# A decayed-neighbour sum with layer norm on one core: four whole-chunk residual products in the products' array mode for sixteen small ones, an earlier last count, and one shared Sqrt step

## The chip, the cores and the metric

One core of a Trainium2 chip runs the whole kernel. The metric is the device time of one execution in microseconds; three runs of the kernel before gave 189.25, 189.58 and 189.69, median 189.58.

## What is computed

The adjacency matrix `adj` is 4096 x 4096 fp32 (0 or 1), the node features `x` 4096 x 64, the weight 64 x 64, the bias 64. Each row sums its last 100 neighbours, the nearest to the row's end with weight 1, each earlier one with half the weight of the next. The result is added to `x` and normalised over the 64 features:

```python
support = input @ weight
mask = (adj != 0).astype(support.dtype)
rank = jnp.cumsum(mask, axis=1)
deg = rank[:, -1:]
k = jnp.minimum(deg, float(MAX_NEIGH))      # 100
pos = rank - (deg - k)
w = mask * jnp.where(pos > 0, DECAY ** (k - pos), 0.0)   # 0.5
out = w @ support + bias
x = _layernorm(x + out, axis=-1)            # (x - mean) / sqrt(var + 1e-5)
```

## The kernel before

**Tiling.** The host hands over `adj` transposed, in blocks of 127 columns by 1024 rows of the graph. The 4096 rows are four chunks (`CH`) of 1024, the 4096 columns 33 blocks; a pair (block, chunk) is one step, 132 in all (`STEPS`). A step's tile has 128 partitions (127 columns and one carry) by 1024 rows. Blocks go from the last column to the first, since the weight of a neighbour depends on how many come after it. `_schedule` (line 6) fixes the order of the steps: twelve rounds of chunks 0, 1, 2, 3, then ten of 0, 1, 0, 2, 3 (steps 48 to 97), so that chunk 0 is done at step 98, then the rest; the last steps of chunks 1, 2 and 3 are 129, 130 and 131.

**A step goes through the engines so.** SyncE (SP) issues the adjacency in pieces of 4 steps (2 and 1 at both ends, 2048, 1024 or 512 KB) into a ring of 20 step slots (line 200), waiting before a piece until its slots have been marked. VectorE (DVE) turns each pair of steps into bf16 marks (`mark`, line 428), and then copies the carry row of the same chunk's previous step, out of the weights, into each (`carry`, line 436). TensorE multiplies the marks by a constant matrix (`count`, line 290: 4 matmuls of 512 columns, bf16), which gives for each neighbour the exponent bits of its power of two, in one of two PSUM buffers. ScalarE (ACT) turns them into int16 (`weigh`, line 372), which read as bf16 are the weights. TensorE multiplies them with the support, split in three bf16 parts (`product`, line 309: 6 matmuls of 512 columns), two steps behind the count (`LAG`), and adds into the chunk's own PSUM bank `sums[:, c]`. Count and product write the two halves of PSUM's partitions by pairs of matmuls, each in array mode 128*64: 128 rows, 64 columns.

**The order of the work** is written out by hand, engine by engine. TensorE's loop (line 340) is: `count(s)`, `product(s - 2)`, then a residual call at some steps. The residual adds the centred `x` (that is, `x` times the matrix `centre`, which takes off the mean over features) to `sums` in fp32. There are sixteen calls, behind steps 10, 14, ... 70 (`RES0` at line 86). Each covers a chunk, a half h of the features' partitions and two row tiles (256 columns), with 64 rows and 64 columns of the array (mode 64*64); an fp32 matmul is two matmul rows in the trace. Its moving operand `x_rows` (line 148) takes every sixteenth element of `xT_sb`.

DVE's loop (line 489) has the marks and the carries, and in steps 8 to 47 one `split_step` a pair, which splits the support into its parts. Chunk 0 is finished early: `copy(0)` behind step 104, its transposes at 108, its squares on ACT at 111, its variance and power on POOL (lines 248 to 256), `norm(0)` behind the last carry.

**The end.** Behind the loop TensorE does `product(129)`, `count(131)`, `product(130)`, `product(131)` (lines 348 to 351). The last step's weights are made in two halves, by ACT and by DVE (line 511). Then `copy` moves the sums to SBUF with the bias (line 470; chunk 1's on ACT, line 394), `turn` transposes them back (line 319), ACT squares (line 386), and DVE sums the squares (`sum_squares`, line 475) and makes each chunk's variance (line 477). Chunks 1 and 2 take their reciprocal root from POOL's power (line 256), one after the other; chunk 3 takes a Sqrt on ACT (line 399), improved by one Heron step on DVE (lines 519 to 525). DVE normalises chunks 3 and 2 (line 484), ACT chunk 1 by eight scalings (line 404), and SP and ACT issue the outputs.

Of the kernel before, what the change touches and what calls it, by code (L numbers as in the profile page):

```python
# [37 lines left out]
def gnn_decay_resnorm_kernel(nc: bass.Bass, xwb: bass.AP, adj: bass.AP, adj_last: bass.AP, out: bass.AP):  # L38
# [4 lines left out]
    fp32, bf16, i16 = mybir.dt.float32, mybir.dt.bfloat16, mybir.dt.int16  # L43
    ALU = mybir.AluOpType
    ACT = mybir.ActivationFunctionType
    AX = mybir.AxisListType

    P = 128
    D = 64
    N = adj_last.shape[0] // 32 * adj_last.shape[1]  # L50
    MAX_NEIGH = 100
    EPS = 1e-5
# [9 lines left out]
    R = TILES // 2  # L62
    C = 1024
    CH = N // C
    TC = C // P
    STEPS = NB * CH
# [16 lines left out]
            before[s] = max(e for e in range(s) if sched[e][1] == c)  # L83
            after[before[s]] = s
    assert final == [98, 129, 130, 131]
    RES0 = 10
    LSB = 128
    TAG = 2 ** 14
    SELF = TAG - LSB
# [11 lines left out]
    with ctx:  # L101
        def sb(name, shape, dt):
            return ctx.enter_context(nc.sbuf_tensor(name, shape, dt))
# [4 lines left out]
        def sem(name):  # L108
# [6 lines left out]
        xT_sb = sb("xT_sb", [P, WCOL + D + 1], fp32)  # L115
# [6 lines left out]
        centre = sb("centre", [P, 2 * D], fp32)  # L122
# [5 lines left out]
        scale = sb("scale", [P, 1], fp32)  # L128
        start_last = sb("start_last", [P, 1], fp32)
        start = sb("start", [P, 1], fp32)  # L130
        sq = sb("sq", [P, TILES, D], fp32)
        ss = sb("ss", [P, TILES], fp32)
        var = sb("var", [P, TILES], fp32)
        mhalf = sb("mhalf", [P, TC], fp32)
        eps = sb("eps", [P, 1], fp32)
        root = sb("root", [P, TC], fp32)
        inverse = sb("inverse", [P, TC], fp32)
        other = sb("other", [P, TC], fp32)
        std = sb("std", [P, TC], fp32)
        rstd = sb("rstd", [P, TILES], fp32)  # L140
        y = sb("y", [P, CH, 2, TC // 2, D], fp32)

        sums = pb("sums", [P, CH, H], fp32)
# [1 line left out]
        sums_pairs = sums[:, :, :].rearrange("p c (k e) -> p (c k) e", e=2 * D)  # L145
        h_ps = [sums[:, c].rearrange("p (n h d) -> p n h d", h=2, d=D) for c in range(CH)]
        w_sb, bias_sb = xT_sb[:, WCOL:WCOL + D], xT_sb[:, WCOL + D:WCOL + D + 1]
        x_rows = [xT_sb[h * D:(h + 1) * D, 1 + 16 * h:1 + 16 * h + N // 2].rearrange("d (p r) -> d r p", r=R)
                  for h in range(2)]

        x_in = [sem(f"x_in{n}") for n in range(2)]
        last_in = sem("last_in")
# [27 lines left out]
        summed_pool, varied_pool = sem("summed_pool"), sem("varied_pool")  # L180
# [27 lines left out]
        @block.gpsimd  # L208
        def _(pool):
            gp = nc.gpsimd  # L210
            gp.memset(w_c[:], 0.0).then_inc(w_zero, 1)
            gp.memset(rule[:], float(-LSB)).then_inc(pool_step, 1)
            gp.memset(centre[:], 0.0).then_inc(pool_step, 1)
            pool.wait_ge(pool_step, 1)
            gp.affine_select(out=rule[:], in_=rule[:], compare_op=ALU.is_gt, fill=0.0, base=0,
                             pattern=[[-1, P]], channel_multiplier=1).then_inc(pool_step, 1)
            gp.memset(scale[:], SCALE).then_inc(pool_step, 1)
            gp.memset(start[:], START).then_inc(pool_step, 1)
            gp.memset(start_last[:], START - TAG).then_inc(pool_step, 1)
            pool.wait_ge(pool_step, 3)  # L220
            gp.affine_select(out=rule[:], in_=rule[:], compare_op=ALU.not_equal, fill=float(SELF), base=0,
                             pattern=[[-1, P]], channel_multiplier=1).then_inc(pool_step, 1)
            pool.wait_ge(pool_step, 7)
            gp.memset(scale[0:1, :], 0.0).then_inc(scaled, 1)
            gp.memset(start[0:1, :], CARRY0).then_inc(scaled, 1)
            gp.memset(start_last[0:1, :], CARRY0 + LSB).then_inc(scaled, 1)
            gp.memset(rule[0:1, :], float(-LSB)).then_inc(pool_step, 1)
            pool.wait_ge(pool_step, 8)
            gp.memset(rule[:, 0:1], 1.0).then_inc(ruled, 1)
            pool.wait_ge(ruled, 1)  # L230
            for h in range(2):
                gp.memset(centre[h * D:(h + 1) * D, h * D:(h + 1) * D], -1.0 / D).then_inc(pool_step, 1)
            pool.wait_ge(pool_step, 10)
            gp.affine_select(out=centre[:], in_=centre[:], compare_op=ALU.not_equal, fill=1.0 - 1.0 / D,
                             base=0, pattern=[[-1, 2 * D]], channel_multiplier=1).then_inc(centre_done, 1)
            gp.memset(ident[:], 0.0).then_inc(ident_done, 1)
            gp.memset(mhalf[:], -0.5).then_inc(mhalf_done, 1)
            gp.memset(eps[:], EPS / 4).then_inc(mhalf_done, 1)
            pool.wait_ge(ident_done, 1)
            gp.affine_select(out=ident[:], in_=ident[:], compare_op=ALU.not_equal, fill=1.0, base=0,  # L240
                             pattern=[[-1, P]], channel_multiplier=1).then_inc(ident_done, 1)
            pool.wait_ge(mhalf_done, 2)
            pool.wait_ge(squared, 1)
            for n in range(6):
                w = D >> n + 1
                if n > 0:
                    pool.wait_ge(summed_pool, n)
                gp.tensor_tensor(sq[:, 0:TC, 0:w], sq[:, 0:TC, 0:w], sq[:, 0:TC, w:2 * w], ALU.add).then_inc(summed_pool, 1)  # L248
            pool.wait_ge(summed_pool, 6)
            gp.tensor_scalar(var[:, 0:TC], sq[:, 0:TC, 0], 1.0 / D, EPS, ALU.mult, ALU.add).then_inc(varied_pool, 1)  # L250
            pool.wait_ge(varied_pool, 1)
            for c in range(3):
                tiles = slice(c * TC, (c + 1) * TC)
                if c > 0:
                    pool.wait_ge(varied, c)
                gp.tensor_tensor(rstd[:, tiles], var[:, tiles], mhalf[:], ALU.pow).then_inc(powered, 1)  # L256

        @block.tensor
        def _(pe):
# [6 lines left out]
                    last = mm(dst, xT_sb[:, lo:lo + P], w_c[:], start=True, stop=True)  # L266
                last.then_inc(supported, 1)

            def residual(n):
                c, h, lo = n // 4, n // 2 % 2, n % 2 * 2  # L270
                rows = slice(h * D, (h + 1) * D)
                tile = c * TC // 2 + lo
                mm(sums[rows, c, lo * P:(lo + 2) * P], centre[rows, rows], x_rows[h][:, tile:tile + 2], start=False, stop=False,  # L273
                   skip_group_check=True)

            def count(s):
                if s < CH:
# [35 lines left out]
            def turn(c):  # L313
                if c == 1:
                    pe.wait_ge(copied_act, 1)
                else:
                    pe.wait_ge(copied, (1, 0, 2, 3)[c])
                for n in range(TC // 2):
                    last = nc.tensor.transpose(h_ps[c][:, n].rearrange("p h d -> p (h d)"),  # L319
                                               hT[:, c, n * P:(n + 1) * P], ident[:])  # L320
                last.then_inc(turned, 1)
# [18 lines left out]
            for s in range(1, STEPS - 1):  # L340
                count(s)
                if s >= LAG:
                    product(s - LAG)
                if RES0 <= s < RES0 + 16 * CH and (s - RES0) % 4 == 0:
                    residual((s - RES0) // 4)
                if s == TURN0:
                    turn(0)
            product(STEPS - 3)
            count(STEPS - 1)
            product(STEPS - 2)  # L350
            product(STEPS - 1)
            turn(1)
# [4 lines left out]
        def _(act):  # L357
# [38 lines left out]
                square(c)  # L396
            act.wait_ge(summed, 3)
            act.wait_ge(mhalf_done, 2)
            nc.scalar.activation(root[:], ss[:, 3 * TC:], ACT.Sqrt, scale=0.25 / D, bias=eps[:, 0:1]).then_inc(rooted, 1)
            act.wait_ge(powered, 2)  # L400
            for n in range(TC // 2):
                for h in range(2):
# [7 lines left out]
        def _(dve):  # L410
# [61 lines left out]
            def sum_squares(c):  # L472
                tiles = slice(c * TC, (c + 1) * TC)
                dve.wait_ge(squared, c + 1)
                v.tensor_reduce(ss[:, tiles], sq[:, tiles, :], AX.X, ALU.add).then_inc(summed, 1)  # L475
                dve.wait_ge(summed, c)
                v.tensor_scalar(var[:, tiles], ss[:, tiles], 1.0 / D, EPS, ALU.mult, ALU.add).then_inc(varied, 1)  # L477

            def norm(c):
                tiles = slice(c * TC, (c + 1) * TC)  # L480
                if c < 3:
                    dve.wait_ge(powered, c + 1)
                dve.wait_ge(turned, c + 1)
                v.tensor_tensor(y[:, c].rearrange("p h r d -> p r h d"),  # L484
                                h_ps[c],
                                rstd[:, tiles].rearrange("p (r h) -> p r h", h=2)[:, :, :, None].broadcast_to(
                                    [P, TC // 2, 2, D]), ALU.mult).then_inc(normed, 1)
# [26 lines left out]
            copy(3)  # L514
            for c in range(1, CH):
                sum_squares(c)
            tiles = slice(3 * TC, 4 * TC)
            dve.wait_ge(rooted, 1)
            v.reciprocal(inverse[:], root[:]).then_inc(stepped, 1)
            dve.wait_ge(stepped, 1)  # L520
            v.scalar_tensor_tensor(other[:], var[:, tiles], 0.25, inverse[:], ALU.mult, ALU.mult).then_inc(stepped, 1)
            dve.wait_ge(stepped, 2)
            v.tensor_tensor(std[:], root[:], other[:], ALU.add).then_inc(stepped, 1)
# [52 lines left out]
```

## Time and profile before

| | us |
|---|---|
| median of three runs | 189.58 |
| the profiled execution | 189.53 |
| its span, first to last instruction | 187.8 |
| TensorE matmul busy (1418 instructions) | 175.0 |
| VectorE busy | 147.1 |
| ScalarE busy | 151.7 |
| GpSimd busy | 15.9 |

The read input is 68.76 MB. Busy time of TensorE counts a pipelined matmul until its modelled end, so that the starts of its matmuls say more of its pace than their durations; here the starts are read. The granted clock of TensorE is 1.00 of its full 2.4 GHz until the last microseconds. The time outside the span is 1.7 us.

### The profile page before, as it was taken

Reading aid. Unit: us, or ns where it says so; the run is one execution under the profiler, and the core shown is the slowest. Engines: PE = TensorE matmul, PEld = TensorE weight load, DVE = VectorE, ACT = ScalarE, POOL = GpSimd, SP = SyncE. Lnnn points to the kernel's source line nnn. Section 1 sums busy time; section 2 is a strip of 40 time slices with the busy share of each in tenths; the row PEclk is TensorE's granted clock in tenths of the full one; section 3 lists DMA queues with packets and bytes.
Section 4 is the critical chain, followed back from the end, with each engine's and each line's share of the span. In section 5 each row is a group of like instructions: output and inputs, shape, how many; then the busy total and the mean of one; then the engine's idle time right before and its main releaser. Section 6 shows DMA issues by size and latency. Waiting matters only on the chain.

```text
span 187.8 us, 3818 instructions
## 1 busy us (share of the span) xinstructions
PE 175.0 (93%) x1418; PEld 86.2 (46%) x1418; DVE 147.1 (78%) x248; ACT 151.7 (81%) x154; POOL 15.9 (8%) x34
## 2 busy tenths in 40 slices
PE   7979999999999999999999999999899999999920
PEld 2656644444444444344434334544355455666520
DVE  4878979999888775757747858798698978989682
ACT  3279977777887777789776798989989989999761
POOL 6000000000000000000000000000000007930051
PEclk9999999999999999999999999999999999999995
DMA  5999999999999999999999999999999999910105
GB/s 194 431 445 426 419 440 422 424 429 436 419 421 433 426 422 429 429 421 426 433 419 429 429 429 419 433 429 422 429 426 412 415 416 407 387 65 3 58 0 168
DMA packets 7441, 70.04 MB, mean 373 GB/s; under 512 B 768, under 2 KB 1792, under 8 KB 3200
## 3 DMA queue, kind: packets, MB, share of 16 engines
q1 hardware_dynamic: 7152, 69.55, 88.3%
q10 hardware_dynamic: 272, 0.26, 0.4%
q8 instruction: 11, 0.18, 0.4%
q14 instruction: 6, 0.05, 0.1%
HBM read 68.76 MB, written 1.05 MB: 372 GB/s over the span
## 4 chain that ended last, share of the span: by engine, by line
PE 84%; DVE 6%; ACT 4%; issue 2%; POOL 1%; POOLq 1%; DVEq 0%
PE sums L309 40%; PE bits L290 30%; PE sums L273 8%; ACT weights L372 4%; DVE marks L428 3%; PE bits L325 3%; PE sums L266 2%; DVE marks L436 1%; POOL rstd L256 1%; POOLq L101 1%; PE sums L319 1%; DVE weights L511 0%; DVE hT L470 0%; DVE ss L475 0%; DVE y L484 0%
## 5 line engine op out<-in xcount | busy, mean ns | idle before, releaser
L372 ACT ACTIVATE weights<-bits,start 128x1024 int16<-128x1024 f32 x128 | 138.6, 1111 | 21.8 <-PE bits L290 21.1
L309 PE MATMUL sums<-weights,parts 128*64 128x512 bf16 x792 | 108.0, 379 | 0.3 <-DVE weights L511 0.3
L290 PE MATMUL bits<-marks,rule 128*64 128x512 bf16 x528 | 80.5, 382 | 3.2 <-DVE marks L436 1.9
L428 DVE TENSOR_SCALAR marks<-adj_sb 128x2048 bf16<-128x2048 f32 (+1 forms) x68 | 77.9, 1146 | 1.2 <-issue 1.0
L436 DVE TENSOR_SCALAR marks<-weights 1x1024 int16<-1x1024 int16 x128 | 50.4, 415 | 30.1 <-ACT weights L372 22.8
L309 PEld LDWEIGHTS sums<-weights,parts 128*64 128x64 bf16 x792 | 47.1, 110 | 38.8 <-ACT weights L372 0.7
L290 PEld LDWEIGHTS bits<-marks,rule 128*64 128x64 bf16 x528 | 28.2, 109 | 41.8 <-DVE marks L436 16.2
L248 POOL TENSOR_TENSOR sq<-sq 128x256 f32<-128x256 f32 (+5 forms) x6 | 6.3, 1053 | 152.2 <-ACT sq L386 151.8
L273 PE MATMUL sums<-xT_sb,centre 64*64 64x256 f32 x32 | 16.8, 612 | 0.0
L361 ACT ACTIVATE support<-sums,scale 128x512 f32<-128x512 f32 x4 | 2.8, 688 | 6.8 <-PE sums L266 6.8
L256 POOL TENSOR_TENSOR rstd<-var,mhalf 128x8 f32<-128x8 f32 x3 | 6.3, 2105 | 14.3 <-DVE var L477 14.3
L325 PE MATMUL bits<-warm 128*128 128x512 bf16 x14 | 5.8, 600 | 1.2 <-DVE warm L452 1.2
L273 PEld LDWEIGHTS sums<-xT_sb,centre 64*64 64x64 f32 x32 | 3.0, 131 | 6.6 <-issue 6.6
L372 ACT ACTIVATE weights<-bits,start_last 128x1024 int16<-128x1024 f32 x4 | 4.1, 1111 | 0.0
L266 PEld LDWEIGHTS sums<-w_c,xT_sb 128*128 128x128 f32 x32 | 3.8, 191 | 0.6 <-issue 0.6
L325 PEld LDWEIGHTS bits<-warm 128*128 128x128 bf16 x14 | 1.9, 142 | 4.6 <-issue 3.4
L266 PE MATMUL sums<-w_c,xT_sb 128*128 128x128 f32 x32 | 4.0, 278 | 0.0
L447 DVE CAST parts<-rest 128x512 bf16<-128x512 f32 (+1 forms) x10 | 3.7, 372 | 0.1
L417 DVE TENSOR_SCALAR marks<-last_sb 32x1024 bf16<-32x1024 f32 x4 | 2.7, 684 | 0.7 <-DMA last_sb<-in_adj_last_dram 0.6
L386 ACT ACTIVATE sq<-sums 128x512 f32<-128x512 f32 x4 | 2.2, 596 | 1.1 <-PE sums L319 1.1
L449 DVE TENSOR_TENSOR rest<-support,parts 128x512 f32<-128x512 f32 (+1 forms) x5 | 3.0, 597 | 0.0
L449 DVE TENSOR_TENSOR rest<-rest,parts 128x512 f32<-128x512 f32 (+1 forms) x5 | 3.0, 597 | 0.0
(51 smaller groups left out, 27.1 us busy)
## 6 DMA issues: line engine op xcount, KB each, us to landing
adj_sb<-in_adj_dram SPq DMA_DIRECT2D x27, 2048.0 KB, 18.7
adj_sb<-in_adj_dram SPq DMA_DIRECT2D x6, 1024.0 KB, 14.3
adj_sb<-in_adj_dram SPq DMA_DIRECT2D x8, 512.0 KB, 15.2
out_dram<-y SPq DMA_DIRECT2D x3, 256.0 KB, 2.4
xT_sb<-in_xwb_dram SPq DMA_DIRECT2D x1, 571.5 KB, 5.5
xT_sb<-in_xwb_dram SPq DMA_DIRECT2D x1, 526.0 KB, 3.7
last_sb<-in_adj_last_dram SPq DMA_DIRECT2D x1, 512.0 KB, 4.5
out_dram<-y ACTq DMA_DIRECT2D x1, 256.0 KB, 2.8
```

The costliest lines, as they stand in the source:

```text
L248: gp.tensor_tensor(sq[:, 0:TC, 0:w], sq[:, 0:TC, 0:w], sq[:, 0:TC, w:2 * w], ALU.add).then_inc(summed_pool, 1)
L256: gp.tensor_tensor(rstd[:, tiles], var[:, tiles], mhalf[:], ALU.pow).then_inc(powered, 1)
L266: last = mm(dst, xT_sb[:, lo:lo + P], w_c[:], start=True, stop=True)
L273: mm(sums[rows, c, lo * P:(lo + 2) * P], centre[rows, rows], x_rows[h][:, tile:tile + 2], start=False, stop=False, skip_group_check=True)
L290: last = mm(bits[rows, s % 2, lo:lo + H], rule[:, rows], marks[s // 2 % MRING][:, m:m + H], start=True, stop=True)
L309: last = mm(sums[h * D:(h + 1) * D, c], parts[:, k, u, a], w[:, h * H:(h + 1) * H], start=(b == NB - 1 and a == 0), stop=(b == 0 and a == ...
L325: mm(bits[:, 0, 0:H], warm[:, 0:P], warm[:], start=True, stop=True)
L372: nc.scalar.activation(weights[s % WRING][:, 0:width], bits[:, s % 2, 0:width], ACT.Relu, bias=b0[:, 0:1]).then_inc(weighed, 1)
L428: v.tensor_scalar(marks[s // 2 % MRING][:, lo:lo + size * C], adj_sb[:, slot:slot + size].rearrange("p s e -> p (s e)"), 0.0, None, ALU.no ...
L436: v.tensor_scalar(marks[s // 2 % MRING][0:1, lo:lo + C].bitcast(i16), weights[e % WRING][0:1, :], CARRY_MAX, None, ALU.min).then_inc(carri ...
L447: v.tensor_copy(parts[:, lo:hi, :, n // 2, :], src[:, lo:hi]).then_inc(split[g], 1)
L449: v.tensor_tensor(rest[:, lo:hi], src[:, lo:hi], parts[:, lo:hi, :, n // 2, :], ALU.subtract).then_inc(split[g], 1)
```

## The change

The residual is done a whole chunk at a time, behind steps 40, 52, 64 and 76: two matmuls of 512 columns each, with all 128 rows of `centre` (which has zeros where the two halves would mix) and 64 columns of the array, as in the products. `count(131)` comes before `product(129)`. The Sqrt, the Heron step and their variance are done for chunks 2 and 3 at once, 16 columns for 8; chunk 1's variance is made by POOL ahead of its power, and POOL has no power for chunk 2.

```diff
-    RES0 = 10
+    RES0, RES_STEP = 40, 12
...
-        x_rows = [xT_sb[h * D:(h + 1) * D, 1 + 16 * h:1 + 16 * h + N // 2].rearrange("d (p r) -> d r p", r=R)
-                  for h in range(2)]
+        x_rows = [xT_sb[:, 1 + 16 * h:1 + 16 * h + N // 2].rearrange("d (p r) -> d r p", r=R) for h in range(2)]
...
-            for c in range(3):
-                tiles = slice(c * TC, (c + 1) * TC)
-                if c > 0:
-                    pool.wait_ge(varied, c)
-                gp.tensor_tensor(rstd[:, tiles], var[:, tiles], mhalf[:], ALU.pow).then_inc(powered, 1)
+            gp.tensor_tensor(rstd[:, 0:TC], var[:, 0:TC], mhalf[:], ALU.pow).then_inc(powered, 1)
+            tiles = slice(TC, 2 * TC)
+            pool.wait_ge(summed, 1)
+            gp.tensor_scalar(var[:, tiles], ss[:, tiles], 1.0 / D, EPS, ALU.mult, ALU.add).then_inc(varied_pool, 1)
+            pool.wait_ge(varied_pool, 2)
+            gp.tensor_tensor(rstd[:, tiles], var[:, tiles], mhalf[:], ALU.pow).then_inc(powered, 1)
...
-            def residual(n):
-                c, h, lo = n // 4, n // 2 % 2, n % 2 * 2
-                rows = slice(h * D, (h + 1) * D)
-                tile = c * TC // 2 + lo
-                mm(sums[rows, c, lo * P:(lo + 2) * P], centre[rows, rows], x_rows[h][:, tile:tile + 2], start=False, stop=False,
-                   skip_group_check=True)
+            def residual(c):
+                for h in range(2):
+                    rows = slice(h * D, (h + 1) * D)
+                    mm(sums[rows, c], centre[:, rows], x_rows[h][:, c * TC // 2:(c + 1) * TC // 2], start=False, stop=False,
+                       skip_group_check=True)
...
-                if RES0 <= s < RES0 + 16 * CH and (s - RES0) % 4 == 0:
-                    residual((s - RES0) // 4)
+                if RES0 <= s < RES0 + RES_STEP * CH and (s - RES0) % RES_STEP == 0:
+                    residual((s - RES0) // RES_STEP)
...
+            count(STEPS - 1)
             product(STEPS - 3)
-            count(STEPS - 1)
             product(STEPS - 2)
...
-            nc.scalar.activation(root[:], ss[:, 3 * TC:], ACT.Sqrt, scale=0.25 / D, bias=eps[:, 0:1]).then_inc(rooted, 1)
+            nc.scalar.activation(root[:], ss[:, 2 * TC:], ACT.Sqrt, scale=0.25 / D, bias=eps[:, 0:1]).then_inc(rooted, 1)
...
                 v.tensor_reduce(ss[:, tiles], sq[:, tiles, :], AX.X, ALU.add).then_inc(summed, 1)
-                dve.wait_ge(summed, c)
-                v.tensor_scalar(var[:, tiles], ss[:, tiles], 1.0 / D, EPS, ALU.mult, ALU.add).then_inc(varied, 1)
...
-                if c < 3:
-                    dve.wait_ge(powered, c + 1)
+                if c == 0:
+                    dve.wait_ge(powered, 1)
...
-            tiles = slice(3 * TC, 4 * TC)
+            tiles = slice(2 * TC, 4 * TC)
+            dve.wait_ge(summed, 3)
+            v.tensor_scalar(var[:, tiles], ss[:, tiles], 1.0 / D, EPS, ALU.mult, ALU.add).then_inc(varied, 1)
             dve.wait_ge(rooted, 1)
             v.reciprocal(inverse[:], root[:]).then_inc(stepped, 1)
             dve.wait_ge(stepped, 1)
+            dve.wait_ge(varied, 1)
```

The scratch tiles `root`, `inverse`, `other` and `std` are made 16 columns wide.

## Rows read from the trace of the kernel before

**Rows 1.** The page: mean busy share of the DMA engines in 40 slices

```profile
DMA  5999999999999999999999999999999999910105
```

**Rows 2.** Table by stage; columns PE, PEld, DVE, ACT, POOL, PEclk, DMA share, GB/s

```profile
22.18:74.23 52.05, 52.05 (x402) 22.66 (x400) 44.24 (x76) 41.38 (x39) 0.00 (x0) 1.00 1.01 427
74.23:109.85 35.62, 35.23 (x275) 15.00 (x273) 23.36 (x37) 28.42 (x27) 0.00 (x0) 1.00 1.01 427
109.85:140.60 30.75, 29.24 (x262) 14.03 (x260) 25.16 (x41) 28.33 (x27) 0.00 (x0) 1.00 1.01 426
```

**Rows 3.** Timeline, TensorE around the residual call behind step 14: start, length, engine, line

```profile
27.62 0.60 PE L290 MATMUL bits<-marks,rule 128*64 128x512 bf16 x4
...
28.06 0.81 PE L309 MATMUL sums<-weights,parts 128*64 128x512 bf16 x6
...
28.80 0.19 PEld L273 LDWEIGHTS sums<-xT_sb,centre 64*64 64x64 f32 x2 [0.41 <-issue]
28.80 1.05 PE L273 MATMUL sums<-xT_sb,centre 64*64 64x256 f32 x2
...
29.78 0.62 PE L290 MATMUL bits<-marks,rule 128*64 128x512 bf16 x4
```

**Rows 4.** SP's adjacency issues in two short windows (one piece; the last two), with landing

```profile
L200 SPq DMA_DIRECT2D adj_sb<-in_adj_dram x1: 328/328/328, 46.7 to 46.7; - x1
...
DMA to landing us min/median/max: 20.8/20.8/20.8
...
L200 SPq DMA_DIRECT2D adj_sb<-in_adj_dram x2: 327/940/1553, 150.8 to 151.1; - x2
...
DMA to landing us min/median/max: 15.3/15.7/16.2
```

**Rows 5.** Timeline of DVE over four steps in the first stage

```profile
28.21 1.23 DVE L428 TENSOR_SCALAR marks<-adj_sb 128x2048 bf16<-128x2048 f32 x1 [1.02 <-issue]
29.55 0.94 DVE L436 TENSOR_SCALAR marks<-weights 1x1024 int16<-1x1024 int16 x2
...
33.10 1.23 DVE L428 TENSOR_SCALAR marks<-adj_sb 128x2048 bf16<-128x2048 f32 x1
```

**Rows 6.** Timeline of TensorE, the counts behind steps 75 and 76

```profile
111.03 0.62 PE L290 MATMUL bits<-marks,rule 128*64 128x512 bf16 x4
...
112.68 0.62 PE L290 MATMUL bits<-marks,rule 128*64 128x512 bf16 x4 [0.39 <-DVE marks L436]
```

**Rows 7.** The matmuls of line 273: duration min/median/max ns, first and last start

```profile
L273 PE MATMUL sums<-xT_sb,centre x32: 603/612/622, 23.4 to 106.1; 64*64 64x256 f32 x32
```

**Rows 8.** Timeline of TensorE, fp32 passes of 128 contiguous columns at the start

```profile
6.85 1.95 PE L266 MATMUL sums<-w_c,xT_sb 128*128 128x128 f32 x16
```

**Rows 9.** Timeline of TensorE, products of 128 and 129, and the last product

```profile
174.55 1.49 PE L309 MATMUL sums<-weights,parts 128*64 128x512 bf16 x12
...
177.40 0.84 PE L309 MATMUL sums<-weights,parts 128*64 128x512 bf16 x6 [0.29 <-DVE weights L511]
```

**Rows 10.** Timeline of all engines, the tail

```profile
176.51 0.75 DVE L511 TENSOR_SCALAR weights<-bits,start 128x512 int16<-128x512 f32 x1 [1.37 <-PE bits L290]
...
180.30 0.68 DVE L475 TENSOR_REDUCE ss<-sq 128x8 f32<-128x512 f32 x1
180.47 3.24 POOL L256 TENSOR_TENSOR rstd<-var,mhalf 128x8 f32<-128x8 f32 x2 [14.27 <-DVE var L477]
...
182.14 1.75 ACT L404 ACTIVATE y<-sums,rstd 128x64 f32<-128x64 f32 x8
...
183.01 1.42 DVE L484 TENSOR_TENSOR y<-sums,rstd 128x512 f32<-128x512 f32 x2
```

**Rows 11.** Timeline of POOL, chunk 0's variance and power

```profile
162.65 0.43 POOL L250 TENSOR_SCALAR var<-sq 128x8 f32<-128x8 f32 x1
163.16 3.04 POOL L256 TENSOR_TENSOR rstd<-var,mhalf 128x8 f32<-128x8 f32 x1
```

**Rows 12.** The page: ACT's output issue, KB, us to landing

```profile
out_dram<-y ACTq DMA_DIRECT2D x1, 256.0 KB, 2.8
```

More of the change, by code:

```diff
@@ L135, in gnn_decay_resnorm_kernel @@
         eps = sb("eps", [P, 1], fp32)
[L136 to L139, printed above, removed]
+        root = sb("root", [P, 2 * TC], fp32)
+        inverse = sb("inverse", [P, 2 * TC], fp32)
+        other = sb("other", [P, 2 * TC], fp32)
+        std = sb("std", [P, 2 * TC], fp32)
         rstd = sb("rstd", [P, TILES], fp32)
```

## The prediction

> **What bounds the kernel now.** First the page: the DMA row stands at 9 until the end of the input, so the adjacency streams at full rate whatever the engines do [rows 1]. Two clocks run beside each other, the transfer's and TensorE's, and the question is which is behind at each point. The table by stage comes next; its bounds are starts of counts (steps are numbered by counting the groups of four count matmuls, one group a step). Steps 10 to 47, with ten residual calls, take 52.05 us and TensorE is busy in all of them. Steps 48 to 73 (six calls) take 35.62 us. Steps 74 to 99 (no call) take 30.75 us, 1.5 of them idle. The DMA share is 1.01 in all three, at 427 GB/s, which is 4.9 us for a piece of four steps [rows 2]. The order of TensorE's work gives unit costs: a step is 0.43 us of count (28.06 - 27.62) and 0.65 of product (three slots of 0.216, two matmuls side by side in each), 1.083 us together; with a residual the next count comes 29.78 - 27.62 = 2.16 us later, and 0.02 are lost in the step behind it, so a call costs 1.10 us [rows 3]. Check: 38 x 1.083 + 10 x 1.10 = 52.2. For the second stage 26 x 1.083 + 6 x 1.10 = 34.8 leaves 0.9 us of stalls; the third has 30.75 - 28.16 = 2.6.
>
> Where is the transfer? The piece of steps 48 to 51 was issued at 46.7 and landed 20.8 later, at 67.5; step 40's piece landed two pieces earlier, at 57.7; the last step landed at 151.1 + 16.2 = 167.3 [rows 4]. From a landing to the first count that it allows are 0.1 us, a mark and a carry: a mark begun at 28.21 is followed by its two carries from 29.55, the first done some 0.4 later, so with the hand-over 1.9 us [rows 5]. Step 48 could have begun at 69.4 and began at 74.23: TensorE is 4.8 us behind the transfer there, and about 7 at the end. That backlog is what the change can remove, no more: the last landing is a floor.
>
> **Part 1, the residual.** Sixteen calls leave TensorE, 17.6 us. But one at steps 10 to 30 costs less than it looks: without it TensorE (4 x 1.083 = 4.33 us a piece) would stand waiting for a piece every 4.9 us. So without the calls the transfer sets the pace from about step 16. DVE's marks, carries and splits of four steps take 33.10 - 28.21 = 4.89 us, just that pace [rows 5], so I allow 0.3 us of lag: step 40 begins at 57.7 + 1.9 + 0.3 = 59.9.
>
> Four calls come, behind steps 40, 52, 64 and 76; let X be the TensorE time of one. Step 48 then begins at 59.9 + 8 x 1.083 + X = 68.56 + X instead of 74.23: a gain of 5.67 - X. From there TensorE is behind the transfer: six calls of 1.10 leave and three X come, 6.6 - 3X. The stalls: between two counts lie 112.68 - 111.03 = 1.65 us instead of 1.08 once in ten steps, ended by a carry on DVE [rows 6], which had waited for a weight of chunk 0 two steps back and for a mark of two steps. A call inside that stretch hides it; before, the one behind step 54 does, after, the one behind step 64: equal. In all this part gives 12.27 - 4X.
>
> X is not in the trace. One half-call (fp32, mode 64*64) is two passes of 256 columns, one matmul row each. Both together are 1.05 us long and one alone 0.60 [rows 3, 7], so the second begins 0.45 behind the first, at 29.25; the next count at 29.78 leaves 0.45 and 0.08 for getting out of the mode, and from the product's end, 28.06 + 0.65 = 28.71, to 28.80 are 0.10 for getting in. Sixteen passes of 128 contiguous columns take 1.95 - 0.17 us, 0.11 each, 0.22 for 256 [rows 8]. So the residual's pass runs at half the speed per column. Two reasons are possible: its moving operand steps by 16 fp32 elements, or the mode. The step stays, the mode goes. I take the step: no row gives a reason why half the rows of the array should be fed more slowly, while the source plainly differs. So 512 columns take 0.90 us; if it was the mode, 0.43.
> The Trainium skill (SBUF — State Buffer, Door 1: The DMA port swizzle) says that SBUF is read in lines of 16 bytes, and that fp32 may step by 4 elements at full rate. By that rule the new pass stays slow; the trace agrees as far as it goes, but doesn't separate step and mode.
>
> How many passes stand in a row? A chunk has two matmuls of two passes each. The bf16 products alternate the column halves and run in pairs. The residual's order is h0, h0, h1, h1; starts keep their order in every row, so only the middle two can overlap: three slots, **X = 2.7**. Bounds: two slots, 1.8; four, 3.6, if fp32 passes on the two halves don't run together. I take three, since the nearest rows, the bf16 ones, overlap. 12.27 - 10.8 gives **-1.47 us**.
> A rule of the Trainium skill speaks against the change (TensorE: Matmul & The Clock Gate, Part 3): weight loads overlap a running matmul only where the row group differs, and in the new mode all share the rows. By it each load would stand free; the price is among the rivals. The trace differs: the second fp32 load lay beside the first pass of the same rows (both loads within 0.19 us) [rows 3].
>
> **Part 2, the last count.** Before: the products of steps 128 and 129, twelve matmuls, from 174.55; behind them, at 174.55 + 1.29 = 175.84, the last count; the last product at 177.40, after a wait of 0.29 for DVE's half of the weights [rows 9]. After: the last count at 174.55 + 0.65 = 175.20. What it waits for is past (its carry, and ACT's weights two steps back), so the product queued behind it loses nothing. DVE's half, 0.67 behind the count and 0.75 long [rows 10], ends at 176.62; the two products end at 175.20 + 0.43 + 1.30 = 176.93, and the last one follows without a wait: **-0.47 us**. The turns follow, as their last copy waits for that product. Were TensorE close on the transfer, the carry would come last and this would be worth about 0.2.
>
> **Part 3, the tail.** DVE's three reductions stand 0.80 us apart (0.68 and a `var`; the second begins at 180.30, the third ends at 180.30 + 0.80 + 0.68 = 181.78, and Sqrt follows) [rows 10]; without the `var`s about 0.60, the 0.68 less the 0.08 by which its instructions overlap. Sqrt begins at 181.4, and sixteen columns for eight add some 0.01 to each of five short operations: norm(3) begins at 182.64 for 183.01, and norm(2), which no longer waits for POOL, ends at 183.94 for 184.43. Chunk 1 goes the other way: POOL makes its own `var`, 0.43 us [rows 11], before a power of 1.64; ACT's eight scalings begin near 182.44 for 182.14 and end at 184.19. Their output lands 2.8 us after issue [rows 12], at 187.0 for 186.7. Now the span's end, 187.8, is SP's output of norm(2): it lies 3.4 behind 184.43, and ACT's landing 1.1 before it. After, SP's would end at 183.94 + 3.4 = 187.3, and ACT's, with the 0.4 or so from a last landing to the end, at 187.4. So ACT's output is last next: **-0.4 us**. Bounds: -0.5, and +0.6 if POOL's small operation took 1.4 us; a power took 3.04 beside DVE's marks for 1.64 alone, so such factors exist.
>
> **Sum.** The profiled execution took 189.53 us (span 187.8 and 1.73 around it), 0.05 under the median of 189.58. 189.53 - 1.47 - 0.47 - 0.4 = **187.2 us**.
>
> **The rivals.**
> Serial passes, slower: fp32 passes on the two halves don't overlap, X = 3.6, 12.27 - 14.4 = -2.1, with parts 2 and 3 (0.87) 1.3 slower: 190.8 us. The mechanism: the calls that leave were half hidden behind the transfer, while three of the new ones stand where TensorE is behind it. It decides from X = 13.1 / 4 = 3.3 on. For it: two strided streams from one memory, and no row with two fp32 matmuls at once. Against it: the bf16 pairs. Chance 0.22.
> Full overlap of the halves, X = 1.8: 12.27 - 7.2 = 5.1, in all 5.9: 183.6. Against it stands the order within the pair. 0.09.
> Weight loads stand free: the load of a pass (two within 0.19 us, so some 0.13 each) is not hidden, X = 2.7 + 4 x 0.13 = 3.2, 12.27 - 12.9 + 0.87 = 0.2: 189.3. Against it, row by row, the loads beside running passes [rows 3]. 0.03. That is the second rule of the Trainium skill named above.
> The mode was the slow thing: 0.43 us a pass, X = 1.3. Then the backlog ends and the transfer binds: the last landing at 167.3, 1.4 us of mark and carry, the last count at 168.7, the last product 0.43 + 1.30 later at 170.4 for 177.40: 7.0, with the tail 7.3, so 182.2. With four slots (X = 1.75) 12.27 - 7.0 + 0.87 = 6.1: 183.4. 0.20.
> The change doesn't do what it says: fp32 in the products' mode still empties the array at both ends, 4 x 0.18 = 0.7: 187.9. Counted with my case.
>
> **How the numbers follow.** My case has 0.46, with a range of its own of 186.2 to 188.4 (pass 0.85 to 0.95, emptying, the tail's bounds). The range of 8 in 10 reaches to the serial case and to the fast ones but for the lower part of the last: 183.0 to 190.9. About 0.2% (0.4 us) is what a measurement here can tell from none. Slower 0.22; same 0.06 (X from 3.2 to 3.4); faster 0.72.
>
> **What would show it.** L273 has 16 passes of 512 columns in mode 128*64; in each call the second begins 0.90 after the first, the third with the second, the fourth 0.90 later. Four equal gaps of 0.9 mean serial; 0.43 means the mode. TensorE idles about 0.5 us a piece from step 16 to 40, step 48 begins near 71.3, and the last landing stays at 167.3 within 0.5. Between last count and last product there is no gap. Sqrt begins 0.4 closer to the squares, and ACT's output lands last. The reasoning would be wrong if TensorE fell behind in steps 16 to 40, or if the DMA row fell under 9 there.

## The result and the profile after

The changed kernel takes 183.56 us (median of 4 runs, 183.34 to 183.64) for 189.63 before: ratio 0.968, 95% interval 0.967 to 0.970. Forecast were 187.2 and a range of 183.0 to 190.9. The profiled execution took 183.34 us, its span 181.6 for 187.8. In the changed kernel's rows most line numbers are one to three lower than before: the residual is L272, the count L289, the product L308, the mark L427.

The page: DMA share in 40 slices, and the chain that ended last by engine.

```profile
DMA  5999999999999999999999999999999999993105
...
PE 54%; DMA 24%; DVE 11%; ACT 4%; issue 2%; SPq 2%; DVEq 0%
```

The DMA row is still full [rows 1], but the chain that ended last now runs through transfers for a quarter of the span; before, there was no DMA in it. A residual call, in the timeline of TensorE and in the view of its line (durations in ns):

```profile
59.91 0.81 PE L308 MATMUL sums<-weights,parts 128*64 128x512 bf16 x6
60.55 1.88 PE L272 MATMUL sums<-xT_sb,centre 128*64 128x512 f32 x4
62.25 0.61 PE L289 MATMUL bits<-marks,rule 128*64 128x512 bf16 x4
```

```profile
L272 PEld LDWEIGHTS sums<-xT_sb,centre x16: 137/137/137, 60.3 to 106.3; 128*64 128x64 f32 x16
L272 PE MATMUL sums<-xT_sb,centre x16: 1017/1026/1064, 60.6 to 107.2; 128*64 128x512 f32 x16
```

The call begins where the product's last slot ends and the next count begins 1.70 us later: X = 1.70, not 2.7. Four passes lie within 1.88 us and each is 1.02 us long. (As in [rows 3] a length reaches to a modelled end, so starts tell the pace: the second pair starts at 1.88 - 1.03 = 0.85 behind the first.) So they run two and two, 0.85 us a slot. Nothing is lost at either end, where [rows 3] shows 0.10 and 0.08, and the weight loads cost nothing visible.

The timeline of TensorE at the counts of steps 104, 108, 111 and 112, and SP's issue of the piece of steps 112 to 115 with its landing:

```profile
139.19 0.60 PE L289 MATMUL bits<-marks,rule 128*64 128x512 bf16 x4
...
143.78 0.61 PE L289 MATMUL bits<-marks,rule 128*64 128x512 bf16 x4
...
147.74 0.60 PE L289 MATMUL bits<-marks,rule 128*64 128x512 bf16 x4
...
148.92 0.62 PE L289 MATMUL bits<-marks,rule 128*64 128x512 bf16 x4
```

```profile
L199 SPq DMA_DIRECT2D adj_sb<-in_adj_dram x1: 328/328/328, 126.4 to 126.4; - x1
...
DMA to landing us min/median/max: 20.6/20.6/20.6
```

That piece landed at 147.0, and the count of step 112 began 1.9 us later, at 148.92: just what a landing allows by [rows 5]. The piece before it landed at 141.9 (issued at 122.0, 19.9 us to landing), and its first count, of step 108, came at 143.78, 1.9 us later too. There TensorE has caught up with the transfer. Behind it come 18 steps in 19.7 us, to the count of step 130 at 168.63 (before 174.12).

The end, all engines, and SP's output issues:

```profile
169.71 0.60 PE L289 MATMUL bits<-marks,rule 128*64 128x512 bf16 x4
...
170.14 2.11 PE L308 MATMUL sums<-weights,parts 128*64 128x512 bf16 x18
...
172.18 1.58 PE L318 MATMUL sums<-ident,hT 128*128 128x128 f32 x12
...
174.28 0.20 POOL L254 TENSOR_SCALAR var<-ss 128x8 f32<-128x8 f32 x1 [13.59 <-DVE ss L474]
...
176.24 1.74 ACT L403 ACTIVATE y<-sums,rstd 128x64 f32<-128x64 f32 x8 [0.53 <-POOL rstd L256]
...
176.74 1.29 DVE L481 TENSOR_TENSOR y<-sums,rstd 128x512 f32<-128x512 f32 x2
178.02 0.49 ACTq L406 DMA_DIRECT2D out_dram<-y  x1
```

```profile
L204 SPq DMA_DIRECT2D out_dram<-y x3: 372/390/403, 169.7 to 178.1; - x3
...
DMA to landing us min/median/max: 2.2/2.2/3.2
```

The last three products stand in one row without the wait of [rows 9]. POOL's variance took 0.20 us. SP's last issue (178.1) and ACT's (178.0) now come together, and SP's is the last to land, 3.2 us after issue, at 181.2; ACT's, 2.8 us after its own, landed at 180.8. Of the 6.2 us by which the span is shorter, 5.49 are there at the count of step 130, 0.5 more at the first turn, 0.2 in the tail.

### The profile page after: what moved, and what is told of

Same layout as the page of the kernel before. It is cut to its first block, busy times and chain, and to the rows that moved or that the text cites. A ratio compares the mean times of both kernels' runs of the same rounds, so it can differ in the third digit from the quotient of the medians.

```text
span 181.6 us, 3784 instructions
## 1 busy us (share of the span) xinstructions
PE 166.9 (92%) x1402; PEld 81.9 (45%) x1402; DVE 146.9 (81%) x246; ACT 152.0 (84%) x154; POOL 14.7 (8%) x34
## 3 DMA queue, kind: packets, MB, share of 16 engines
HBM read 68.76 MB, written 1.05 MB: 384 GB/s over the span
## 4 chain that ended last, share of the span: by engine, by line
PE 54%; DMA 24%; DVE 11%; ACT 4%; issue 2%; SPq 2%; DVEq 0%
PE sums L308 29%; DMA adj_sb<-in_adj_dram 24%; PE bits L289 21%; DVE marks L427 6%; PE sums L272 4%; ACT weights L371 3%; DVE marks L435 2%; DVE ss L474 1%; SPq L199 1%; DVE rest L448 1%; PE sums L318 1%; DVE hT L469 0%; DVE y L481 0%; ACT sq L385 0%; DVEq L101 0%
## 5 line engine op out<-in xcount | busy, mean ns | idle before, releaser
L308 PE MATMUL sums<-weights,parts 128*64 128x512 bf16 x792 | 107.4, 379 | 0.0
L289 PE MATMUL bits<-marks,rule 128*64 128x512 bf16 x528 | 80.2, 382 | 5.7 <-DVE marks L435 4.1
L427 DVE TENSOR_SCALAR marks<-adj_sb 128x2048 bf16<-128x2048 f32 (+1 forms) x68 | 78.1, 1148 | 4.0 <-issue 3.4
L435 DVE TENSOR_SCALAR marks<-weights 1x1024 int16<-1x1024 int16 x128 | 49.8, 417 | 21.6 <-ACT weights L371 14.6
L308 PEld LDWEIGHTS sums<-weights,parts 128*64 128x64 bf16 x792 | 45.7, 110 | 39.8
L289 PEld LDWEIGHTS bits<-marks,rule 128*64 128x64 bf16 x528 | 27.3, 110 | 45.3 <-DVE marks L435 20.8
L272 PE MATMUL sums<-xT_sb,centre 128*64 128x512 f32 x16 | 7.5, 1029 | 0.0
L251 POOL TENSOR_TENSOR rstd<-var,mhalf 128x8 f32<-128x8 f32 x1 | 3.1, 3099 | 0.1
L469 DVE TENSOR_SCALAR hT<-sums,bias_c 128x512 f32<-128x512 f32 x3 | 2.1, 741 | 0.5 <-PE sums L308 0.5
```

The lines of the kernel that those rows point to most:

```text
L251: gp.tensor_tensor(rstd[:, 0:TC], var[:, 0:TC], mhalf[:], ALU.pow).then_inc(powered, 1)
L272: mm(sums[rows, c], centre[:, rows], x_rows[h][:, c * TC // 2:(c + 1) * TC // 2], start=False, stop=False, skip_group_check=True)
L289: last = mm(bits[rows, s % 2, lo:lo + H], rule[:, rows], marks[s // 2 % MRING][:, m:m + H], start=True, stop=True)
L308: last = mm(sums[h * D:(h + 1) * D, c], parts[:, k, u, a], w[:, h * H:(h + 1) * H], start=(b == NB - 1 and a == 0), stop=(b == 0 and a == ...
L427: v.tensor_scalar(marks[s // 2 % MRING][:, lo:lo + size * C], adj_sb[:, slot:slot + size].rearrange("p s e -> p (s e)"), 0.0, None, ALU.no ...
L435: v.tensor_scalar(marks[s // 2 % MRING][0:1, lo:lo + C].bitcast(i16), weights[e % WRING][0:1, :], CARRY_MAX, None, ALU.min).then_inc(carri ...
```

## The experiments

**The parts alone.** e1 is the kernel before with the new residual; e2 with only `count(131)` ahead of `product(129)`; e3 with only the shared Sqrt and POOL's variance. Their edits are parts of the diff above.

> The kernel before with the new residual alone (four whole-chunk calls, all rows of the array), order of the last count and the tail as before. The trace of the changed kernel shows a call at 1.70 us of TensorE, and step 130's count 5.49 us earlier. If the parts add, this kernel takes 189.6 - 5.5 = 184.1 us, and its last count comes behind the product of step 129, with a wait ahead of the last product. If part of the gain only came from the parts together, it is slower than 184.4.

> The kernel before with the last count ahead of the product of step 129, nothing else. Theory: 0.5 us less, 189.1, with no gap ahead of the last product. Rival: the reorder is worth something only where TensorE is nearer the transfer: 189.6.

> The kernel before with the shared Sqrt and Heron step and POOL's own variance for chunk 1 alone. Theory: norm(2) ends 0.4 us sooner, but its output lands only 0.2 sooner, since SP's and ACT's output issues now come within 0.1 us of each other: 189.4. Rival (the tail as forecast): 0.4 less, 189.2.

Measured: e1 184.19 us (ratio 0.972, 0.970 to 0.973), e2 188.94 (0.996, 0.995 to 0.998), e3 189.07 (0.998, 0.996 to 0.999), before 189.54 beside them. The residual is 5.4 of the 6 us. e2's trace has 2.81 us from the count of 130 to the last product (173.95 to 176.76) for 3.28 before (174.12 to 177.40), the 0.47 of the forecast. e3's last landing comes 9.02 us behind the first turn (177.93 to 186.95) for 9.25: 0.23. Its runs can't tell 0.2 from 0.4: their median lies even under the rival's 189.2, and the interval spans 0.1 to 0.7 us.

**What makes the call cheap: the mode, or the halves side by side?** e4 takes the changed kernel's whole-chunk calls back into mode 64*64:

```diff
-                    mm(sums[rows, c], centre[:, rows], x_rows[h][:, c * TC // 2:(c + 1) * TC // 2], ...
+                    mm(sums[rows, c], centre[rows, rows], x_rows[h][:, c * TC // 2:(c + 1) * TC // 2], ...
```

with `x_rows` as before.

> The changed kernel, but the four whole-chunk calls go back to 64 rows and 64 columns of the array, h = 0 and h = 1 in opposite corners; source and columns stay. If the gain is in calling once a chunk with both halves running together, a call costs 1.70 and 0.2 for entering and leaving the mode: 1.9 us, 184.4 in all. If it needs the products' mode (the 64-row matmuls run one after the other), a call costs 3.6 us and the time is 183.6 + 4 x 1.9 = 191.2.

184.11 us. TensorE's timeline:

```profile
60.46 0.81 PE L309 MATMUL sums<-weights,parts 128*64 128x512 bf16 x6
61.20 1.91 PE L273 MATMUL sums<-xT_sb,centre 64*64 64x512 f32 x4
63.04 0.62 PE L290 MATMUL bits<-marks,rule 128*64 128x512 bf16 x4
```

The product's slots end at 61.11, so a call costs 1.93 us: the mode is worth 0.23 of it. The four passes run two and two here as well. A chunk cost 4 x 1.10 = 4.4 us before; 2.5 of the 2.7 us saved come with the whole-chunk call in whatever mode. Some 1.9 of them are the passes, which run side by side (8 x 0.45 = 3.6 us one after the other before, 1.7 now), and some 0.6 that the mode is entered and left once and not four times.

e12 makes the opposite mixture: the kernel before, sixteen calls of one half each, in the products' mode (`centre[:, rows]`, `x_rows` as changed).

> The kernel before, its sixteen calls where they were and of 256 columns, but with all rows of the array as in the products. No emptying of the array and a pass of 0.43: a call holds one half of the columns for 0.86 us, 0.24 less than before: 16 x 0.24 = 3.8 us less of TensorE, 185.7. If the other half goes on with counts meanwhile, a call costs nearer half, 0.45, and the time falls towards the floor, 183.6 to 184.4. If the mode is worth nothing: 189.5.

184.91 us (0.975, 0.973 to 0.977), between the cases named. Its timeline at the call behind step 14 is the clearest view of how the array takes its work (ACT's row stands in its own timeline):

```profile
27.99 0.81 PE L308 MATMUL sums<-weights,parts 128*64 128x512 bf16 x6
28.64 0.60 PE L272 MATMUL sums<-xT_sb,centre 128*64 128x256 f32 x1
28.64 0.59 PE L289 MATMUL bits<-marks,rule 128*64 128x512 bf16 x2
29.06 0.61 PE L272 MATMUL sums<-xT_sb,centre 128*64 128x256 f32 x1
29.07 0.40 PE L308 MATMUL sums<-weights,parts 128*64 128x512 bf16 x1
29.50 0.40 PE L289 MATMUL bits<-marks,rule 128*64 128x512 bf16 x1
29.50 0.40 PE L308 MATMUL sums<-weights,parts 128*64 128x512 bf16 x1
29.73 0.38 PE L289 MATMUL bits<-marks,rule 128*64 128x512 bf16 x1
```

```profile
30.15 2.19 ACT L371 ACTIVATE weights<-bits,start 128x1024 int16<-128x1024 f32 x2 [0.84 <-PE bits L289]
```

While the residual's two passes hold one half of the columns (28.64 and 29.06), the other half starts two count matmuls of step 15 and, at 29.07, a matmul of the next product. The count's matmuls on the first half begin at 29.50: they stand before that product in the program and start behind it. So each half of the columns takes its own matmuls in order, and starts across the halves don't keep the program's order.

What the count tells the other engines still covers both halves. Its semaphore is carried by its last matmul in the program, which stands on the half that ran ahead and had ended by 29.23 (28.64 + 0.59). ACT, which waits for it, begins only at 30.15, right behind the end of the other half's last count matmul (29.73 + 0.38 = 30.11).

e5 asks the same of the changed kernel: each residual matmul cut in two of 256 columns, so that four passes of h = 0 stand ahead of four of h = 1.

```diff
+                    for lo in range(0, TC // 2, 2):
+                        mm(sums[rows, c, lo * P:(lo + 2) * P], centre[:, rows],
+                           x_rows[h][:, c * TC // 2 + lo:c * TC // 2 + lo + 2], ...
```

> The changed kernel, each residual matmul cut in two of 256 columns, all of h = 0 ahead of all of h = 1. If the two column halves of the array take their matmuls independently of each other, each in its own order, a call stays at 1.7 us and the time at 183.6. If only neighbours in the program run together, seven or eight passes of 0.43 stand in a row: 3.0 to 3.4 us a call, 183.6 + 4 x 1.3 to 1.7 = 188.8 to 190.4.

183.49 us; the eight passes run two at a time, and the next count comes 1.77 us after the first:

```profile
60.52 1.98 PE L273 MATMUL sums<-xT_sb,centre 128*64 128x256 f32 x8
62.29 0.65 PE L290 MATMUL bits<-marks,rule 128*64 128x512 bf16 x4
```

**What makes a pass slow: the step or the mode?** e6 is the kernel before and e7 the changed one, each with `xT_sb`'s neighbouring columns as the moving operand (which adds the wrong rows of x).

> The kernel before, its sixteen calls in mode 64*64 as they are, but reading 256 neighbouring columns of x instead of every sixteenth (so it adds the wrong rows of x). If the step of the source makes the pass slow, a pass takes 0.22 instead of 0.45 and a call 0.6 instead of 1.10: TensorE stays on the transfer to step 48 and gains 0.5 x 6 behind it, 7 us in all, near the transfer's floor: 182.5 to 183.5. If the mode makes it slow: 189.6, passes at 0.45.

> The changed kernel reading 512 neighbouring columns of x (so it adds the wrong rows of x). Step theory: passes of 0.43, a call of 0.85, 4 x 0.85 = 3.4 us less TensorE work, but the transfer is the floor: about 1.1 less than the changed kernel, 182.4. Other theory (fp32 on one half of the columns is slow by itself): passes stay at 0.85, 183.6.

The matmuls of the residual's line in e6, with the timeline of its call behind step 14, and then in e7:

```profile
L273 PE MATMUL sums<-xT_sb,centre x32: 376/402/427, 23.7 to 100.4; 64*64 64x256 f32 x32
```

```profile
27.93 0.81 PE L309 MATMUL sums<-weights,parts 128*64 128x512 bf16 x6
28.67 0.64 PE L273 MATMUL sums<-xT_sb,centre 64*64 64x256 f32 x2
29.25 0.62 PE L290 MATMUL bits<-marks,rule 128*64 128x512 bf16 x4
```

```profile
L272 PE MATMUL sums<-xT_sb,centre x16: 592/592/593, 60.9 to 105.5; 128*64 128x512 f32 x16
```

They are 612 ns in [rows 7] and 1026 in the changed kernel: 0.21 us less for 256 columns in the old mode, 0.43 less for 512 in the new. Between starts a pass goes from 0.45 us to 0.27 in the old mode (0.64 less the 0.38 of one) and from 0.85 to 0.43 in the new. So the step costs 40% of a pass in the one and half in the other. With the step kept, the new mode gains a pass next to nothing (0.85 for 512 columns, twice 0.45 before): of the mode theory nothing is left. But the times missed: 184.39 for 182.5 to 183.5, and 183.54 for 182.4. e7's calls took half of the changed kernel's time on TensorE (0.86 us for 1.70), and it ended no sooner. e6 shows less: its sixteen calls of 0.67 us (29.25 - 27.93 - 0.65) come to 10.7 us, more than the changed kernel's 6.8, and it lacks parts 2 and 3, some 0.7 us.

**Where the floor is**, the earliest end that the transfer allows. e8 moves the four calls to steps 14, 22, 30 and 38 (`RES0, RES_STEP = 14, 8`); e9 leaves them out, and with them x.

> The changed kernel with its four calls behind steps 14, 22, 30 and 38 in place of 40, 52, 64 and 76. There TensorE idles 0.5 us a piece, so most of each call is hidden. Theory: step 48 begins about 1.2 us later than in the changed kernel, step 100 about 3 earlier, and the transfer's last landing becomes the floor: 182.4. Rival: the calls delay the marks and with them the issues, and the last landing moves out by a us or more: 183.6 or slower.

> The changed kernel with no residual call at all (so x is left out of the sum). If from about step 104 on the transfer and the unchanged order of the last 28 steps set the end, TensorE's work ahead of it is worth nothing more: 183.5, the count of step 104 at 138.9 as in three other kernels. If the calls still cost, 4 x 1.7 = 6.8 us less work gives up to 1.3 us: 182.3.

183.46 and 183.62 us: the same as the changed kernel. In it, the four calls cost nothing. In e9, the counts of steps 104 and 112:

```profile
139.14 0.62 PE L289 MATMUL bits<-marks,rule 128*64 128x512 bf16 x4 [1.36 <-DVE marks L433]
...
149.25 0.62 PE L289 MATMUL bits<-marks,rule 128*64 128x512 bf16 x4
```

TensorE stood idle 1.36 us ahead of step 104, waiting for marks and the transfer, and began it when the changed kernel did. e8's expectation for step 100, some 3 us sooner, held only in part (133.12 for 134.87, 1.75 sooner), and its time of 182.4 missed. From there on the pieces of four steps bind, then the order of the last steps.

e10 and e11 have steps 100 to 123 in pieces of two; e11 has the early calls too.

```diff
-    sizes = [2, 2] + [4] * ((steps - 4 - 20) // 4) + [2] * 4 + [1] * 8
+    sizes = [2, 2] + [4] * ((steps - 4 - 36) // 4) + [2] * 12 + [1] * 8
```

> The changed kernel with the adjacency of steps 100 to 123 in twelve pieces of two steps in place of four pieces of four and four of two. Step 112 then needn't wait for the landing of step 115. Theory: in the changed kernel TensorE's own chain arrives at step 104 only 0.3 us behind the transfer, so only some 0.2 us come off: 183.3. Rival: the smaller transfers run slower and land later: 183.9.

> As the kernel with small pieces, and the four residual calls behind steps 14, 22, 30 and 38. Now TensorE is ahead at step 100, and the first of each small pair is there 2.4 us sooner, so the last landings become the floor: count of step 130 near 167.5, time 182.4. Rival: the early calls are worth nothing here either, 183.4.

183.30 us (0.967, 0.965 to 0.968) and 182.57 us (0.963, 0.962 to 0.965); e9 beside them had 0.969 (0.967 to 0.970). e10 can't be told from the changed kernel, e11 can. In e11 step 104's count comes at 137.31, step 131's at 169.03, 1.5 us behind the last landing of 167.5. So e11 is near the floor that the prediction had named, and is the fastest kernel of the study, 3.7% under the kernel before.

## Why the prediction was wrong, step by step

**The step that failed** is the sentence "starts keep their order in every row, so only the middle two can overlap: three slots, X = 2.7". The rows had it only for pairs that alternate the halves, which look the same by either reading. e12 shows starts out of order across the halves, e5 shows four against four in pairs. X was 1.70, and the rest of the sum gives the gain nearly as it came: 12.27 - 4 x 1.70 = 5.47, and 5.49 were there at the count of step 130. That these agree to 0.02 is luck. The changed kernel's count of step 8, ahead of every residual call, already came 0.31 us earlier in its trace (19.71 for 20.02). e2 and e3, which keep the old residual and had that count at 19.75 and 19.73, reached step 130 at 173.95 and 173.87; against them the gain is 5.2 to 5.3. And the gain had been 5.73 at step 100 (134.87 for 140.60), before TensorE met the transfer. It was the full-overlap rival (183.6), which had 0.09, and whose objection, "the order within the pair", was this same step.

**Bound before, and the backlog.** Right: step 40's count came at 59.45 (59.9), TensorE waited for each piece from step 12 on, step 48 began at 69.82 (68.56 + 1.70 = 70.3), the last landing stayed at 167.2.

**The pass** was sized 0.90 and took 0.85; that the step makes it slow was right (e6, e7). A cost of changing the mode was right too but small: 0.23 a call (e4), and none of it is left in the new mode. The rival of weight loads that stand free, by which a call would be 0.5 us longer, isn't borne out: the loads of 137 ns begin at 60.3, under the product's matmuls, and the call holds nothing but its two slots.

**The floor** was misplaced. It was taken from the last landing; the kernels with half the residual work (e7), with early calls (e8) and with none (e9) took 183.46 to 183.62 us, some 1.1 above the 182.4 or so that this floor gave for them. A piece of four is usable when its last step has landed, and the last 28 steps keep their order, stalls included (19.7 us for the 18 steps behind step 112, 1.08 each and 0.2 of stalls). The rival "the mode was slow", at 182.2, was thus wrong in its number as well. It didn't touch the forecast, but it caps the gain: below X = 1.7 the sum 12.27 - 4X promises more, and e7 (X of 0.86) and e9 (none) got nothing of it.

**The last count:** 0.47 forecast; from the count of step 130 to the last product 0.47 in e2's trace and in the changed kernel's (171.44 - 168.63 = 2.81 for 3.28). **The tail:** 0.4 forecast, 0.2 measured. ACT's output was to land last and SP's did. POOL's variance was put at 0.43 and took 0.20, so against the turns ACT's scalings began 0.1 later and not 0.3. norm(2) ended 0.41 sooner, as said (0.49), but its output landed 3.2 us after its issue, and in e2, which has the old tail, 3.0. ACT's left in the same instant, 0.5 us ahead in e2; that this is the cause is argued from the issue times and wasn't tried.

**Chances.** The case that the forecast was made for, 186.2 to 188.4, had 0.46. Slower had 0.22 for serial passes; no row before had two fp32 matmuls at once, and the changed kernel's rows rule it out. The measured time lies near the low end of the range, where the full-overlap case had put it; the forecast gain was 2.4 us and the measured one 6.1.

## What to carry to other kernels

Count array time by column half: sum each half's passes and take the larger, whatever the program's order between them; a call that fills only one half costs the other half's time, unless work behind it may start there. When TensorE's work is taken out ahead of a stream, look for the first piece boundary where it meets the transfer, not the last landing: all that is saved beyond that point is waiting. Then make the pieces finer there, and put work that must be done into the stretch where the engine waits anyway (e11).

## What the hardware showed that was not expected

Two fp32 matmuls on the two column halves, stepping by 16 elements, run side by side at 0.85 us for 512 columns. One alone beside bf16 work takes 0.42 for 256 (28.64 to 29.06 in e12): the second strided stream costs nothing. In mode 64*64 two matmuls in opposite corners also run side by side (e4: four passes of 1.03 to 1.05 us within 1.91). And the array lets one half run ahead of the other by at least two matmuls of the next step and one of its product, while the semaphore of the count still rises only when both halves are through (e12).
